# Spreading the next tile's preparation over later steps of the down-projection loop

## What was changed

The eight steps of squares stay two behind each of groups 0 to 3. The scores move from behind group 3 to behind group 4, the normalisation's chain and the transposes of the scores from 4 to 5, the gating chains 0 and 1 from 5 to 6, where chains 2 and 3 already stand, and the transposes of the gates (`emit_gating_post`) from 6 to 7.

```diff
             if s + 1 < NS1:
-                if kr <= 2:
+                if kr <= 3:
                     for _ in range(2):
                         if nxt_steps:
                             nxt_steps.pop(0)()
-                elif kr == 3:
+                elif kr == 4:
                     while nxt_steps:
                         nxt_steps.pop(0)()
                     emit_scores(s + 1)
-                elif kr == 4:
+                elif kr == 5:
                     sx_r2 = emit_chain2(s + 1, nb2)
                     emit_score_fix(s + 1, sx_r2)
                     emit_gating_pre(s + 1)
-                elif kr == 5:
+                elif kr == 6:
                     emit_gating_chain(s + 1, 0)
                     emit_gating_chain(s + 1, 1)
-                elif kr == 6:
                     emit_gating_chain(s + 1, 2)
                     emit_gating_chain(s + 1, 3)
+                elif kr == 7:
                     emit_gating_post(s + 1)
                     gq_done[s + 1] = P.count("gq")
```

## The computation

```python
scores = xf @ Wr.T                                  # 64 experts
top_vals, top_idx = jax.lax.top_k(scores, TOPK)     # 16 of them
gates = jax.nn.softmax(top_vals, axis=-1)
G = jnp.zeros((N, K), xf.dtype).at[jnp.arange(N)[:, None], top_idx].set(gates)
h = jnp.einsum('nd,krd->nkr', xf, A)                # 64 x 16 = 1024 columns
out = jnp.einsum('nkr,kdr->nd', h * G[:, :, None], B)
```

## Where the time went without the edit

| | |
|---|---|
| time, median of 2 runs | 1561.12 us (1524.85 and 1597.38) |
| the profiled execution | 1522.37 us, its span 1520.7 us (core 4) |
| spans of the 8 cores | 1498.8 to 1520.7 us |
| TensorE (PE) matmuls busy | 992.4 us, 65% |
| VectorE (DVE) busy | 455.2 us, 30% |
| ScalarE (ACT) busy | 195.1 us, 13% |
| mean granted TensorE clock of core 4 | 0.802 |
| chain that ended last | PE 38%, DMA 26%, DVE 11%, issue 10% |

### Profiler output for the unedited kernel

The page is one execution under the profiler, slowest core; times in us unless marked ns, Lnnn a source line. Parts: engine busy times, 40 slices in busy tenths (PEclk is TensorE's granted clock), DMA queues, the critical chain, the costliest instruction groups (busy, mean ns, idle before and its releaser), DMA issues.

```text
span 1520.7 us, 13194 instructions; the slowest of 8 cores (1498.8 to 1520.7 us)
## 1 busy us (share of the span) xinstructions
PE 992.4 (65%) x3767; PEld 397.8 (26%) x3837; DVE 455.2 (30%) x954; ACT 195.1 (13%) x402; POOL 179.0 (12%) x221
## 2 busy tenths in 40 slices
PE   0425524777677569544288658667867927998985
PEld 0113313222122112211123323322333403443432
DVE  0032211636446447602421222222121002443332
ACT  0410002242342432100100100010011000000000
POOL 4610000161251443100000000000000000000000
PEclk9965555788888888868678878878888968999998
DMA  8200000883863625998200020002004274777776
GB/s 167 78 1 0 0 7 32 299 250 125 272 213 104 201 84 155 235 163 215 89 1 0 1 110 1 0 1 111 0 1 67 44 194 138 284 269 249 276 249 222
DMA packets 25088, 186.59 MB, mean 123 GB/s; under 512 B 7544, under 2 KB 8313, under 8 KB 12474
## 3 DMA queue, kind: packets, MB, share of 16 engines
q1 hardware_dynamic: 8842, 84.52, 15.8%
q0 software_dynamic: 12720, 34.11, 12.9%
q10 hardware_dynamic: 3456, 67.11, 12.0%
HBM read 119.15 MB, written 83.89 MB: 134 GB/s over the span
## 4 chain that ended last, share of the span: by engine, by line
PE 38%; DMA 26%; DVE 11%; issue 10%; POOL 6%; another core or an unknown queue 4%; ACT 3%; DVEq 1%; ACTq 0%; POOLq 0%; SPq 0%
PE psA L965 14%; DMA XF<-xsp_f 10%; DMA xsp_b<-U 6%; PE psA L1053 4%; POOL sqs L272 4%; PE ps L811 3%; DMA Bt_hi<-bt_in 3%; DMA X<-xsp_b 2%; PE psX L858 2%; PE psA L699 2%; DMA U<-u_in 2%; DVE sqs L805 2%; PE ps L277 1%; PE psS L676 1%
## 5 line engine op out<-in xcount | busy, mean ns | idle before, releaser
L965 PE MATMUL psA<-X,At_sb 128*128 128x512 bf16 x998 | 249.6, 409 | 1.9 <-issue 0.8
L1053 PE MATMUL psA<-htl_b,Bt_hi 128*128 128x512 bf16 x502 | 134.6, 388 | 39.7 <-DMA Bt_hi<-bt_in 39.1
L1060 DVE SCALAR_TENSOR_TENSOR XF<-psA,XF 128x512 f32<-128x512 f32 x128 | 88.2, 691 | 195.9 <-PE psA L1053 115.7
L1053 PE MATMUL psA<-htl_a,Bt_lo 128*128 128x512 bf16 x502 | 134.3, 389 | 15.7 <-DVE XF L1060 15.2
L965 PEld LDWEIGHTS psA<-X,At_sb 128*128 128x128 bf16 x1024 | 105.5, 104 | 138.1 <-issue 38.0
L272 POOL TENSOR_TENSOR sqs<-ubf 128x512 bf16<-128x512 bf16 x128 | 131.0, 1056 | 64.2 <-ACT ubf L259 33.7
L264 PE MATMUL ps<-ubf,sumw 128*128 128x512 bf16 x127 | 58.3, 459 | 91.3 <-ACT ubf L259 89.0
L699 PE MATMUL psA<-ln1w,cm_T 128*128 128x512 bf16 x309 | 94.7, 403 | 0.7 <-issue 0.5
L720 DVE TENSOR_TENSOR U<-U,cvt 128x512 f32<-128x512 f32 x128 | 89.9, 702 | 13.4
L259 ACT CAST ubf<-U 128x512 bf16<-128x512 f32 x128 | 74.0, 616 | 132.1 <-PE ps L264 43.5
L715 DVE TENSOR_TENSOR cvt<-psA,Rb 128x512 f32<-128x512 f32 x128 | 87.7, 685 | 10.9 <-PE psA L705 10.8
(11 more groups left out here) (228 smaller groups left out, 697.8 us busy)
## 6 DMA issues: line engine op xcount, KB each, us to landing
xsp_f<-U ACTq DMA_DIRECT2D x16, 2048.0 KB, 10.4
XF<-xsp_f SPq DMA_DIRECT2D x32, 1024.0 KB, 5.0
y_out<-XF ACTq DMA_DIRECT2D x8, 4096.0 KB, 17.6
U<-u_in SPq DMA_DIRECT2D x12, 2048.0 KB, 10.2
xsp_b<-U POOLq DMA_DIRECT2D x16, 1024.0 KB, 13.0
X<-xsp_b SPq DMA_DIRECT2D x3, 4096.0 KB, 13.7
At_sb<-at_in POOLq DMA_DIRECT2D x32, 256.0 KB, 47.5
X<-xsp_b SPq DMA_DIRECT2D x2, 2048.0 KB, 11.9
```

The source lines that it names most:

```text
L965: P.op("tensor", lambda e, kr=kr, db=db, pb=pb, xb=xb: e.matmul(psA.ap()[:, pb * 512:(pb + 1) * 512], At_sb.ap()[:, db * 1024 + kr * 128:d ...
L1053: P.op("tensor", lambda e, d=d, kbo=kbo, kb=kb, pb=pb, s1=s1, bt=bt: e.matmul(psA.ap()[:, pb * 512:(pb + 1) * 512], bt.ap()[:, kbo * DM + ...
L1060: P.op("vector", lambda e, dd=dd, pb=pb, xf=xf: e.scalar_tensor_tensor(xf.ap()[:, dd * 512:(dd + 1) * 512], psA.ap()[:, pb * 512:(pb + 1) ...
```

## Timing with the edit

About level: a run takes 0.44% less time than it did.

| | before | after |
|---|---|---|
| median time | 1524.81 us (29 runs) | 1516.74 us (30 runs) |
| ratio after / before | | 0.9956, 95% interval 0.9943 to 0.9969 |
| profiled execution, its time | 1522.37 us | 1518.58 us |
| spans of the 8 cores | 1498.8 to 1520.7 us | 1496.1 to 1517.0 us |

Six of the 29 runs before and two of the 30 after were more than 1.5% longer than the fastest of their kernel; the ratio, here and in the experiments, leaves such runs out. It makes the change worth 6.7 us of 1524.8, by its interval 4.7 to 8.7; the two medians, over all runs, are 8.1 us apart.

What follows compares the result with a forecast made beforehand. TensorE was taken to set the pace, with pauses for the next tile's preparation; 2 us from the gates' pauses and 8 us from the load of X take 10 us off about 1525, giving 1515 us, range 1503 to 1529.

Steps and rivals of the forecast that it cites:

- The pause before the transposes hardly shrinks: TensorE's pause before the gates' transposes: 9.88 us before, about 9.2 after, as chains 0 and 1 lose group 6's cover.
- The size of that step: Shrinking of the pause before the gates' transposes, less the 0.68 us gated product: 0.6 us in each of three tiles, 2 in all.
- The load of X is hidden: Before the next tile's first squares: the gates' pause and transposes, some 12 us, cover the load's rest; 4.8 + 3.3 = 8 us saved.
- The scores and the normalisation's chain only move; their waits stay: Scores and normalisation's chain in the next tile's preparation: they only change place, their waits stay; no saving counted.
- The sum: Whole kernel: 10 us off the faster time before of about 1525, giving 1515 us.
- the end of the kernel only shifts with the stretch: End of the kernel: it shifts with the saving, as the loads of B wait for these groups; no size of its own.
- The clock as the way to the other side: Groups after a pause: nine more on the slow side, 2.1 us each, would give 1534 us; slower by over 2%: chance 0.03.

## Afterwards

### Why the prediction was right

The main cause of the 6.7 us (0.4%) that the change saved is the load of X. X has two buffers, so the load for tile 2 can start only when the last group of tile 0 has read its buffer, and the load for tile 3 when that of tile 1 has. Before, one group of matmuls stood between that point and the first squares that need the data, and TensorE waited 6.1 us in tile 1 and 5.3 in tile 2 (mean of 8 cores). On core 4 the load took 12.9 us from its issue to its landing (median of the two) and the group 7.8. Now the gates' pause and transposes stand there as well, 12.8 us from the issue to the start of the next group, and 2.2 us of idle time remain before each of the first squares, the time that the squares themselves take to start. That is 7.0 us of the 8.1 by which this part of the kernel, from the first transpose of tile 0's gates to the last matmul of tile 3's groups, became shorter (mean of 8 cores). With the load held back until the transposes were done, and nothing else changed, 4.8 of the 8.1 us were lost again, and the kernel's ratio went from 0.9956 to 0.9981. Of the two waits themselves 4.7 of 7.0 us came back: the group that then covered the load was a slow one, with 9.8 us from the issue to its end against 7.8.

**The pause before the transposes hardly shrinks.** Right. The prediction said that running group 7 beside the gating chains looks like a gain but isn't, because the two chains that had run beside group 6 lose that cover. Before, the pauses of the three tiles summed to 29.7 us, after to 28.5. With the transposes moved alone, both groups cover the chains, the pauses sum to 6.8 us and the kernel took 1494.4 us, ratio 0.9823. With the chains moved alone nothing covers them, the pauses sum to 51.5 us and the ratio was 1.0125. The change is the sum of the two: -22.9 and +21.8 us of pause, -1.1, and 1.2 measured.

**The size of that step** was put at 0.6 us per tile, 2 in all; it measured 0.4 per tile, 1.2. The prediction took off the whole duration of the gated product (VectorE's multiplication of a group's result by the gates), 0.68 us, that had stood between the chains and now stands behind them. The trace of the kernel before shows that it cost the chains less:

```profile
1002.73 0.32 DVE L888 TENSOR_SCALAR gtf<-e_sb,z_sb,r2c 128x64 f32<-128x64 f32 x1
1003.15 0.28 DVE L876 TENSOR_SCALAR sT_sb<-psA,r2c 128x64 f32<-128x64 f32 x1
...
1006.62 0.31 DVE L888 TENSOR_SCALAR gtf<-e_sb,z_sb,r2c 128x64 f32<-128x64 f32 x1
1006.85 0.68 DVE L989 TENSOR_TENSOR htl_b<-psA,grep 128x512 bf16<-128x512 f32 x1
1007.45 0.28 DVE L876 TENSOR_SCALAR sT_sb<-psA,r2c 128x64 f32<-128x64 f32 x1
```

From the last step of one chain to the first of the next it is 0.42 us without the product between them and 0.83 with it: 0.41 us, which is what each pause shrank by.

**The load of X is hidden.** Right in kind: the pause and the transposes were to cover the rest of the load, which was put at 8 us and measured at 7.0. I took both waits from the slowest core alone: its wait in tile 1 was 6.8 us, while the eight cores lay between 5.3 and 7.6 with a mean of 6.1. And I took 2.0 us for what stays when the data are there; it is 2.2 at the first squares of a tile.

**The scores and the normalisation's chain only move; their waits stay.** Right for the waits: the wait of TensorE for that chain, summed over three tiles of core 4, was 22.0 us before and 21.7 after. The matmuls of the scores themselves became faster, see the clock below.

**The sum.** Predicted were 10 us off and 1515 us; measured were 6.7 us off by the ratio (4.7 to 8.7) and a median of 1516.7. The stretch itself is 8.1 us shorter, so 1.9 us of the miss is the two terms above. The remaining 1.4 us lie within the ratio's interval. That the end of the kernel only shifts with the stretch, as the prediction said, is not contradicted, but one execution of each can't show it to a microsecond or two: what lies behind the stretch took 299.8 us before and 302.0 after, while from core to core of the kernel before it ran from 293.6 to 308.2.

**The clock as the way to the other side.** The fear was that the new order puts nine more groups of matmuls on the slow side, 2.1 us each. In sum it did not come: TensorE's time at work in the stretch was 356.5 us before and 355.1 after, 355.3 with the pauses cut to 6.8 us and 356.4 with them at 51.5. But part of it did happen and was made up for elsewhere, which the prediction had not foreseen: that the two cancel was luck. The 32 groups took 252.6 us in sum after the change instead of 247.4 (mean of 8 cores), as much as two or three groups more on the slow side. The scores, which had stood behind squares, now stand behind a full group: on core 4 their 32 matmuls took 7.10 us in each tile instead of 8.96, 7.87 and 8.97, at a granted clock of 1.00 instead of 0.78, 0.90 and 0.79. Summed over the tiles they took 21.0 us instead of 24.1 (mean of 8 cores; 21.0 too with the chains moved alone and with the load held back, where the scores stand at the new place as well, and 23.6 with the transposes moved alone, where they stand at the old), and the squares took 1.6 us less.

The clock does show the pause: in the changed kernel it was granted in full in group 7, 0.67 of full speed on average in the 9 us pause, 0.50 (1.2 of 2.4 GHz) in the transposes and 0.76 over the group behind them, whose 31 matmuls took 9.06 us against 7.08. By the Trainium skill, page "TensorE: Matmul & The Clock Gate", section "What's actually happening", an idle array drops to the lower clock and sustained work brings back the higher one; the trace agrees with that for this pause. But there is one such pause per tile in either order, so its price of 2 us a tile is paid before and after. Cutting the pause does not save it either: with the transposes moved alone the pause in tile 0 was 2.45 us and the clock 0.99 in it, yet 0.50 in the transposes, and the groups behind them still took 9.1, 9.4 and 8.9 us in the three tiles, as the groups behind the full pause had before the change (9.1, 9.1 and 9.4; from a group's start to its first small matmul, mean of 8 cores), where a fast one takes 7.0.

### What to carry to other kernels

When a wait is moved behind more independent work, count what covered it before. Here some 17.6 us pass from the start of a group to the transposes while the serial chains run: beside two groups of 7.7 us about 2 us of it are bare, beside one group between 9 and 10, beside none 17. The transposes moved alone, without the chains, were worth four times the whole change (27 us against 6.7). Look too at what else hangs on the place that moves: here a load that is released at the end of a group started to run under a pause that was there in any case, and that was nearly all of the gain. Take a wait that depends on a DMA from all cores, not from the slowest.

### What the runs showed that I had not expected

A group that starts right behind a long pause covers more of a load than a group in the middle of a run, since it runs longer: 9.56 us against 7.08 for 31 matmuls. With the load of X held back until the transposes were done, and so issued at the start of such a group, TensorE stood idle for 4.6 us on average before the first squares, against 5.7 in the kernel before, where the load was issued at the start of a fast group. So part of the clock's price came back there, since the next step waited for a DMA.

The chip's time follows such a local saving only loosely in one execution: the same code ahead of the first transpose of tile 0's gates ended on core 4 at 758.6 us before and 749.5 after, 9 us apart, more than the change is worth. The mean over the same stretch on all eight cores, and not the span, made the effect readable.
